# Transformer block on 8 cores: the prologue rearranged around an early silu, keys copied by GpSimd, other waits ahead of the adds, and a new program order

## What was changed

- ScalarE computes silu ahead of the roots of the layer norm, and then loads the table of exponential and logarithm.
- TensorE absorbs the query weights before it turns the first tiles. W_UQ is no longer repeated: three products per head write to three groups of partitions. Its weights (mla_qk) are loaded before x_rest. There are 13 + 8 + 4 warming matmuls instead of 8 + 6.
- The rotary part of the query weights is scaled in stages of its own (wq_rope, wq_rope_low).
- GpSimd copies the upper part of the keys from k1 to k2; ScalarE had written both from PSUM.
- An add (sum_up) waits for the add before first, and then, for k > 0, only for the exponentials of the tile that it adds.
- All positions in AT and all banks in BANKS are drawn anew. The gain of layer 0 goes ahead of the last adds, as do all four rope stages; the products for bias, absorb and mod_rows move.

The positions of the prologue's stages and a few others, then the code. Lists of new numbers are left out, as are new semaphores.

```diff
 AT = dict(
...
-    silu=(6.50,),
-    mod_cols=(6.75,),
-    thrice=(8.50,),
-    absorb_q=(9.39,),
-    wq_hi=(13.14,),
-    k_three=(18.07,),
-    rows_out=(40.18,),
-    values=(16.58,),
-    gate_output=(62.79,),
-    gate_down=(82.12,),
-    root=(5.50, 9.24),
-    down_q=(13.53, 14.02),
-    down_k=(14.51, 15.71),
-    k_hi=(16.37, 17.48),
-    k_two=(16.96, 18.59),
-    mod_rows=(38.73, 39.35),
-    gate=(43.24, 57.11),
-    absorb=(21.42, 24.38),
-    bias=(21.94, 22.99),
-    gain_up=(103.82, 158.56),
-    turn1=(7.70, 8.40, 12.89),
-    rope=(27.75, 29.60, 31.45, 105.47),
+    silu=(7.43,),
+    mod_cols=(7.74,),
+    wq_rope=(15.54,),
+    wq_rope_low=(16.87,),
+    absorb_q=(9.71,),
+    wq_hi=(17.32,),
+    k_three=(19.61,),
+    rows_out=(22.43,),
+    values=(25.35,),
+    gate_output=(47.05,),
+    gate_down=(85.78,),
+    root=(9.21, 13.28),
+    down_q=(14.35, 14.84),
+    down_k=(13.49, 17.95),
+    k_hi=(14.57, 19.03),
+    k_two=(15.31, 19.77),
+    mod_rows=(20.26, 21.60),
+    gate=(38.88, 43.76),
+    absorb=(22.57, 23.59),
+    bias=(16.90, 18.81),
+    gain_up=(74.66, 183.74),
+    turn1=(11.69, 12.38, 15.76),
+    rope=(31.45, 33.30, 35.15, 37.00),
...
-READERS = dict(turn1=1, mod_cols=1, absorb_q=2, down_q=2, down_k=2, mod_rows=1, values=1, absorb=1, bias=1, shift=1, query=2, pair=1, rows=1, scores=1, values_of=1,
+READERS = dict(turn1=1, mod_cols=1, absorb_q=2, down_q=2, down_k=1, mod_rows=1, values=1, absorb=1, bias=1, shift=1, query=2, pair=1, rows=1, scores=1, values_of=1,

...
@@ -567,11 +569,12 @@
 
         @block.tensor
         def _(pe):
+            pe.wait_ge(ones_set, 1)
+            keep_warm(pe, g, banks[0].data, 13)
+
             def modulation_columns():
                 bank = use["mod_cols", 0]
                 bank.wait_free(pe)
-                pe.wait_ge(ones_set, 1)
-                keep_warm(pe, g, bank.data, 8)
                 pe.wait_ge(early_in, 16)
                 pe.wait_ge(silu_done, 1)
                 for i in range(2):
@@ -582,7 +585,7 @@
                 bank = use["turn1", j]
                 bank.wait_free(pe)
                 if j == 0:
-                    keep_warm(pe, g, bank.data, 6)
+                    keep_warm(pe, g, bank.data, 4)
                 for n, i in enumerate(TURNS[j]):
                     pe.wait_ge(xn_done, i + 1)
                     w = rows1(i).stop
@@ -593,12 +596,14 @@
             def absorb_q():
 
                 bank = use["absorb_q", 0]
-                pe.wait_ge(thrice, 1)
-                bank.wait_free(pe)
+                bank.wait_free(pe)
+                pe.wait_ge(early_in, 16)
+                keep_warm(pe, g, bank.data, 8)
+                pe.wait_ge(mla_qk_in, 16)
                 for h in range(H):
-                    pe.matmul(bank.data[0:SPLIT, h * DC:(h + 1) * DC], wuq3[:, h, :], wuk[:, h, :], start=True, stop=True)
-                for h in range(H):
-                    mm = pe.matmul(bank.data[0:DC, H * DC + h:H * DC + h + 1], wuk[:, h, :], wuq[:, h, DC:DC + 1], start=True, stop=True)
+                    for j in range(SPLIT // DC):
+                        pe.matmul(bank.data[j * DC:(j + 1) * DC, h * DC:(h + 1) * DC], wuq[:, h, 0:DC], wuk[:, h, :], start=True, stop=True)
+                    mm = pe.matmul(bank.data[SPLIT:P, h:h + 1], wuk[:, h, :], wuq[:, h, DC:DC + 1], start=True, stop=True)
                 mm.then_inc(bank.full, 1)
 
             def down_q(j):
@@ -659,6 +664,7 @@
                     use["query", u, j].wait_read(pe)
                 if u == 0:
                     pe.wait_ge(g.filled, FILLS)
+                    pe.wait_ge(k_two_done, 2)
                     for j in range(2):
                         use["down_k", j].wait_read(pe)
                 bank.wait_free(pe)
@@ -964,22 +970,20 @@
                 act.activation(hT_all[:, cols], bank.data[:, 0:cols.stop - cols.start], ACT.Identity, bias=mod_cols[:, 0:1],
                                scale=scale1[:, 0:1]).then_inc(bank.free, 1)
 
-            def repeat_weights():
-                act.wait_ge(mla_qk_in, 16)
-                act.activation(wuq3.rearrange("p h (n c) -> p h n c", c=DC), wuq[:, :, None, 0:DC].to_broadcast([P, H, SPLIT // DC, DC]),
-                               ACT.Identity).then_inc(thrice, 1)
+            def rope_weights():
+                act.wait_ge(rows_in, 32)
+                for c in (0, LAT):
+                    act.activation(g.bq[c + DC:c + LAT, :], bqr[c + DC:c + LAT, :], ACT.Identity, scale=QK_SCALE)
+                    act.activation(g.wq[:, :, c + DC:c + LAT], wqr, ACT.Identity, scale=QK_SCALE).then_inc(wq_rope_done, 1)
 
             def absorbed_q():
                 bank = use["absorb_q", 0]
                 bank.wait_full(act)
-                act.wait_ge(rows_in, 32)
                 for c in (0, LAT):
                     act.activation(g.wq[:, :, c:c + DC], bank.data[0:SPLIT, 0:H * DC].rearrange("p (h c) -> p h c", h=H),
-                                   ACT.Identity, scale=QK_SCALE)
-                    act.activation(g.wq[:, :, c + DC:c + LAT], wqr, ACT.Identity, scale=QK_SCALE)
+                                   ACT.Identity, scale=QK_SCALE).then_inc(wq_hi_done, 1)
                 for c in (0, LAT):
-                    act.activation(g.bq[c + DC:c + LAT, :], bqr[c + DC:c + LAT, :], ACT.Identity, scale=QK_SCALE)
-                    bias = act.activation(g.bq[c:c + DC, :], bank.data[0:DC, H * DC:H * DC + H], ACT.Identity, scale=QK_SCALE)
+                    bias = act.activation(g.bq[c:c + DC, :], bank.data[SPLIT:P, 0:H], ACT.Identity, scale=QK_SCALE)
                 bias.then_inc(bank.free, 1)
 
             def cq_hi(j):
@@ -992,11 +996,6 @@
                 bank = use["down_k", j]
                 bank.wait_full(act)
                 act.activation(g.k1[:, j * BANK:(j + 1) * BANK], bank.data[:, :], ACT.Identity, bias=ec("bkv")).then_inc(k_hi_done, 1)
-
-            def k_two(j):
-                bank = use["down_k", j]
-                bank.wait_full(act)
-                act.activation(g.k2[0:LAT, j * BANK:(j + 1) * BANK], bank.data[0:LAT, :], ACT.Identity, bias=ec("bkv")[0:LAT, :]).then_inc(bank.free, 1)
 
             def k_three():
 
@@ -1156,8 +1155,8 @@
                     if c == FC - 1 and grp is not GROUPS[-1]:
                         act.preload_act_table_set(EXP_LN)
 
...
@@ -1199,14 +1198,20 @@
                 dve.tensor_scalar(xn[rows1(i), i, :], x1(i), mv[rows1(i), i, 0:1], rstd1[rows1(i), i:i + 1],
                                   ALU.subtract, ALU.mult).then_inc(xn_done, 1)
 
+            def rope_weights_low():
+                for n, c in enumerate((0, LAT)):
+                    dve.wait_ge(wq_rope_done, n + 1)
+                    low = g.wq[2 * DC:SPLIT, :, c + DC:c + LAT]
+                    dve.scalar_tensor_tensor(out=low, in0=wqr[2 * DC:SPLIT], scalar=QK_SCALE, in1=low, op0=ALU.mult, op1=ALU.subtract)
+
             def query_weights():
 
                 bank = use["absorb_q", 0]
-                bank.wait_read(dve, but=1)
+                dve.wait_ge(wq_hi_done, 2)
                 for c in (0, LAT):
-                    for at, full in ((c, bank.data[2 * DC:SPLIT, 0:H * DC].rearrange("p (h c) -> p h c", h=H)), (c + DC, wqr[2 * DC:SPLIT])):
-                        low = g.wq[2 * DC:SPLIT, :, at:at + DC]
-                        last = dve.scalar_tensor_tensor(out=low, in0=full, scalar=QK_SCALE, in1=low, op0=ALU.mult, op1=ALU.subtract)
+                    low = g.wq[2 * DC:SPLIT, :, c:c + DC]
+                    last = dve.scalar_tensor_tensor(out=low, in0=bank.data[2 * DC:SPLIT, 0:H * DC].rearrange("p (h c) -> p h c", h=H), scalar=QK_SCALE,
+                                                    in1=low, op0=ALU.mult, op1=ALU.subtract)
                 last.then_inc(bank.free, 1)
 
             def cq_low(j):
@@ -1219,7 +1224,7 @@
             def k_low(j):
 
                 bank, cols = use["down_k", j], slice(j * BANK, (j + 1) * BANK)
-                bank.wait_read(dve, but=1)
+                dve.wait_ge((k_hi_done, k_three_done)[j], 1)
                 low = g.k1[LAT:P, cols]
                 dve.scalar_tensor_tensor(out=low, in0=bank.data[LAT:P, :], scalar=ec("bkv")[LAT:P, :], in1=low,
                                          op0=ALU.add, op1=ALU.subtract).then_inc(bank.free, 1)
@@ -1449,7 +1454,7 @@
                 y = bank.data[0:w, 0:len(grp.tiles) * D].rearrange("p (t d) -> p t d", d=D)
                 dve.tensor_tensor(rows[0:w, tiles, :], rows[0:w, tiles, :], y, ALU.add).then_inc(bank.free, 1)
 
...
@@ -1471,6 +1476,12 @@
                     for i, n in enumerate(("qs", "ks")):
                         pool.tensor_scalar(gain[:, l, i, :], g.ffn_col(l, n), (LOC_SCALE, 1.0)[i], None, ALU.mult).then_inc(gain_done, 1)
                 pool.wait_ge(gain_done, 2 * DEPTH)
+
+            def k_two(j):
+
+                cols = slice(j * BANK, (j + 1) * BANK)
+                pool.wait_ge(k_hi_done, j + 1)
```

(147 more changed lines are left out.)

146 lines of the change are left out of this document (57 added, 89 removed), and 30 rows, old and new, of tables (exps, reduce, scores, values_of).

## What the kernel has to compute

```python
mod = (silu(c) @ wmod).reshape(B, 6, 1, D)        # sa, ca, ga, sb, cb, gb; ga and gb kept away from 0
h = layernorm(x) * (1 + ca) + sa
# latent attention
c_q, c_kv = h @ W_DQ + b_DQ, h @ W_DKV + b_DKV
q = concat(c_q @ W_UQ + b_UQ, c_q @ W_QR + b_QR)   # per head 128 + 32
k = concat(c_kv @ W_UK + b_UK, h @ W_KR + b_KR)
o = softmax(q k^T / sqrt(160)) (c_kv @ W_UV + b_UV)
x = x + ga * (o @ W_O + b_O)
h = layernorm(x) * (1 + cb) + sb
for l in range(2):                                 # local transformer
    q, k, v = split(shift_token(h) @ wqkv[l]); q, k = rotary(l2norm(q) * qs, l2norm(k) * ks)
    h = h + local_attention(q, k, v) @ wo[l]
    a, g = split((layernorm(shift_token(h)) * lg + lb) @ w1[l] + b1[l])
    h = h + (a * gelu(g)) @ w2[l] + b2[l]
x = x + gb * h
```

## The kernel as it stood

| | |
|---|---|
| median of 3 runs | 273.83 us (273.62 to 274.26) |
| profiled execution | 274.94 us |
| its slowest core, span | 273.2 us |
| all cores, span | 269.4 to 273.2 us |
| PE, DVE, ACT, POOL busy | 241.8, 192.6, 154.4, 150.9 us |
| first query product / first reduction / first exponential | 28.8 / 30.7 / 42.0 us |
| GpSimd's adds, first start to last end | 45.2 to 122.7 us |

### Its profile

How to read it: one execution, slowest core, us unless ns; L and a number is a source line. 1 busy time by engine, 2 the same in 40 slices (tenths; PEclk the granted TensorE clock), 3 DMA queues, 4 the chain that set the end, 5 groups by cost and what they waited for, 6 DMA issues and landing times.

```text
span 273.2 us, 7720 instructions; the slowest of 8 cores (269.4 to 273.2 us)
## 1 busy us (share of the span) xinstructions
PE 241.8 (89%) x2833; PEld 165.2 (60%) x2833; DVE 192.6 (71%) x469; ACT 154.4 (57%) x326; POOL 150.9 (55%) x163
## 2 busy tenths in 40 slices
PE   5099879989899999979599898999989998899993
PEld 5096645546455555548347666776676686567792
DVE  0443898999999996535698999376658898834331
ACT  0656525666675665640245775854386965692262
POOL 8100543868978899994466875452515467444010
PEclk9999998999999999999989999999999999999996
DMA  6898000000000000000003101000001022010000
GB/s 147 201 309 290 20 1 0 2 4 2 2 1 2 2 4 0 2 4 2 0 0 82 37 7 39 23 2 0 4 0 41 2 61 62 1 23 2 1 20 24
DMA packets 3902, 9.76 MB, mean 36 GB/s; under 512 B 647, under 2 KB 1451, under 8 KB 3610
## 3 DMA queue, kind: packets, MB, share of 16 engines
q1 hardware_dynamic: 3722, 8.94, 12.2%
q10 hardware_dynamic: 144, 0.33, 0.4%
HBM read 6.57 MB, written 0.30 MB: 25 GB/s over the span
## 4 chain that ended last, share of the span: by engine, by line
PE 48%; DVE 18%; POOL 8%; issue 7%; ACT 4%; DVEq 0%; POOLq 0%; ACTq 0%
PE bank L781 8%; POOL third L1516 8%; PE bank L857 4%; PE bank L667 4%; PE bank L910 3%; PE bank L668 3%; PE bank L679 3%; DVE max_part L1236 3%; PE bank L922 3%; PE bank L639 2%; PE bank L874 2%; DVE first L1365 2%; PE bank L832 2%; PE bank L791 2%; DVE local_neg_max L1391 1%
## 5 line engine op out<-in xcount | busy, mean ns | idle before, releaser
L1031 ACT ACTIVATE second<-bank 128x464 f32<-128x464 f32 x80 | 40.6, 559 | 27.1 <-PE bank L668 18.5
L1236 DVE TENSOR_REDUCE max_part<-bank 116x1 f32<-116x512 f32 x80 | 49.7, 675 | 1.8 <-PE bank L639 1.7
L1516 POOL TENSOR_TENSOR third<-third,second 128x580 f32<-128x580 f32 x28 | 39.8, 1421 | 5.2 <-POOL third L1516 3.6
L1532 POOL TENSOR_TENSOR first<-first 128x512 f32<-128x512 f32 (+1 forms) x20 | 25.3, 1271 | 18.2 <-DVE first L1365 18.2
L667 PE MATMUL bank<-q,k 128*128 128x464 f16 (+1 forms) x128 | 31.0, 293 | 1.6 <-DVE max_part L1236 0.8
L781 PE MATMUL bank<-ffn,rows_hT 128*128 128x512 f32 (+1 forms) x60 | 31.7, 638 | 0.7 <-DVE rows_hT L1350 0.5
L668 PE MATMUL bank<-q,k 128*128 128x464 f16 (+1 forms) x128 | 30.7, 292 | 0.0
L1516 POOL TENSOR_TENSOR third<-second 128x580 f32<-128x580 f32 x16 | 22.9, 1428 | 14.0 <-ACT second L1031 12.2
L1539 POOL TENSOR_TENSOR first<-first,local_rinv 128x512 f32<-128x512 f32 (+1 forms) x20 | 20.6, 1044 | 9.8 <-DVE local_rinv L1386 9.3
L1546 POOL TENSOR_TENSOR local_diag<-mask,local_neg_max 128x256 bf16<-128x256 bf16 (+1 forms) x20 | 12.1, 613 | 22.6 <-DVE local_neg_max L1391 22.6
L679 PE MATMUL bank<-second,val 128*32 128x145 f32 x512 | 20.4, 291 | 0.5 <-ACT second L1031 0.4
(11 more groups left out here) (191 smaller groups left out, 538.2 us busy)
## 6 DMA issues: line engine op xcount, KB each, us to landing
ffn<-in_ffn SPq DMA_DIRECT2D x2, 1668.0 KB, 18.7
v_cross<-v_own SPq DMA_DIRECT2D x18, 130.0 KB, 2.2
mla_vo<-in_mla_vo SPq DMA_DIRECT2D x1, 644.0 KB, 8.8
first<-in_rope SPq DMA_DIRECT2D x1, 640.0 KB, 19.8
early<-in_early ACTq DMA_DIRECT2D x1, 321.5 KB, 6.7
x<-in_x_own SPq DMA_DIRECT2D x1, 320.0 KB, 6.5
first<-in_mla_qk SPq DMA_DIRECT2D x1, 260.0 KB, 9.7
wmod<-in_wmod SPq DMA_DIRECT2D x1, 256.0 KB, 7.3
```

What stands on the lines that cost most here:

```text
L1031: act.activation(out, of, ACT.Exp).then_inc(bank.free, 1)
L1236: dve.tensor_reduce(max_part[0:T, u % 2, t, j:j + 1], bank.data[0:T, :], AX.X, ALU.max, negate=True).then_inc(bank.free, 1)
L1516: pool.tensor_tensor(sums[:, u % 2, n, :], before, probs[:, part[k + 1], :], ALU.add).then_inc(sum_step, 1)
L1532: pool.tensor_tensor(both, both, flat(rot_sin[0:t.w, t.two, i]), ALU.add).then_inc(added[i], 1)
```

## Expected

TensorE's order bounds the prologue, then GpSimd's adds from about 60 to 122.7 us. First query 4 us earlier, less 1.5 (gain of layer 0) and 1.5 (waits), plus 1.3 for redrawn order: -2.3 us, 271.5 us, between 267.5 and 276.0.

## Timing with the edit

The kernel after takes 264.77 us (264.57 to 266.25), the kernel before beside it 273.73 us (273.62 to 274.26).

What follows compares the result with a forecast made beforehand.

Steps and rivals of the forecast that it cites:

- the redrawn order: Attention and the two layers behind it: the new order gives another 1.3 us, with a spread of 2 either way.
- The step on silu: Prologue, ScalarE: silu first spares a root its separate table, about 1.3 us, and transposes start nearer to 15 than 17.15.
- The step on the absorbing: Prologue, TensorE: absorbing query weights before the transposes takes 3.6 us off the path, less about 2 us for the bias product.
- the products of the bias: Prologue, TensorE: the bias product moves ahead of the queries and costs about 2 us.
- The step from the query to the adds: First query to first add: no term of its own; the first query's gain of about 4 us was carried on whole.
- The step on the waits: GpSimd's adds: some 88 waits now follow the wait for the add before; at most 3.1 us lost, 1.5 counted.
- GpSimd sets the end of attention: From about 60 to 122.7 us GpSimd bounds the kernel, its adds of 1.41 us following each other with 0.17 us between.
- The gain of layer 0: GpSimd: its 1.47 us now come before the last of the 44 adds instead of behind it, counted as 1.5 us lost.
- The copies of the keys: GpSimd: the copies moved onto it fill idle time.

## Review

### Why the prediction missed: the direction was right, the size was not

The prediction gave 271.5 us with a range of 267.5 to 276.0; the kernel took 264.77, and 273.73 before. It had attention end 1 us earlier and gave 1.3 us more to the redrawn order. In the traces the last of GpSimd's adds ends 7.2 us earlier (122.7 to 115.5 us), and the two local layers take 2.9 us less.

**The main cause is silu's place on ScalarE.** Before, ScalarE reached silu only at 13.26 us, behind two table loads for the roots and one of its own, each 1.28 us, while its input had landed by about 7.4 us (issued at 0.72, 6.7 us to landing). From the trace of before:

```profile
8.83 1.28 ACT L949 ACT_TABLE_LOAD   x1 [8.83 <-DVE mv L1182]
10.12 0.30 ACT L949 ACTIVATE lnv<-mv,eps 128x5 f32<-128x5 f32 x1
10.44 1.28 ACT L951 ACT_TABLE_LOAD   x1
...
13.26 0.20 ACT L941 ACTIVATE silu_c<-early 128x1 f32<-128x1 f32 x1
```

TensorE's first real product needs silu, and the next warming matmuls, the transposes and the absorbing of the query weights all stand behind that product in its order. With silu moved first and nothing else changed, the kernel before took 269.45 us, 1.7% less than beside it (4.7 us of the 9.0), its first query came 5.9 us earlier and its first add 4.4 us. With silu moved back and the rest of the change kept, it took 271.62 us, a ratio of 0.988 where the whole change has 0.968 (5.5 us), and its first add came 7.9 us later and its last 8.0. On the median of the eight cores silu alone brings the first add from 43.6 to 37.9 us, and the whole change to 39.2: at the first add the rest of the rearranged prologue only pays for what the new order costs behind it. The rest of the gain lies along the adds (3.1 us) and in the local layers.

**The step on silu failed in its size.** It counted one spared table load, 1.3 us, and took the transposes to start near 15 us instead of 17.15. With silu alone moved they started at 11.09, 6.1 us earlier, and silu itself 6.1 us earlier, at 7.19. Three loads no longer stand on the way to silu: the two for the roots, since logarithm and exponential share the table that is now loaded behind silu, and silu's own, which is loaded at 1.16 us, before its data is there; the roots themselves no longer stand on it either. In the whole change the transposes start at 13.28, as more warming and the absorbing were put ahead of them. The page of the Trainium skill "ScalarE: Activation LUTs", in "What ACT_TABLE_LOAD costs", measures a load at about 1283 ns; the trace agrees with 1.28 us. That page adds a drain of about 1380 ns to each, and here the trace does not agree: before, the load that began at 8.83 us ended at 10.11, and the logarithm began at 10.12. In its section "Table sets: the hidden batching unit" the Trainium skill's page gives one load for a logarithm and an exponential after it, as they have a set in common. Before, the trace shows two, at 8.83 and 10.44 us; with the common set loaded by hand ahead of them, there is none between them.

**The step on the absorbing had the wrong reason.** It took the whole block of 3.6 us off the path by its new place. The block still stands ahead of the transposes in TensorE's order, but it shrank. A product is recorded as two passes. 48 passes of 32 rows for the wide products, with 16 narrow ones between them, took 1.0 us on the slowest core at a mean granted clock of 0.57, and 0.7 us on cores that had 1.00. 16 passes of 96 rows and 16 narrow ones took 3.6 us before at 1.00, and 3.8 us with the old form put back at the new place and the rest of the change kept. That run took 269.22 us, 3.3 us more than the change by the ratios. In the trace of the change a new set of four passes starts every 0.05 to 0.07 us, though each pass lasts 0.19 to 0.28: products on different groups of columns run beside each other. The Trainium skill's page "TensorEngine Tiling (Array Packing)" says under "Key Properties" that tiles work independently, and by that the trace agrees. The step also charged 2 us for the products of the bias, which now stand ahead of the first query; they take 2.1 us there (1.08 and 1.05). It left out that the product of the latent values, 1.87 us, moved the other way, from ahead of the first query to behind it. Together, the first query came 7.8 us earlier, and not 4.

**The step from the query to the adds was missing.** The prediction let the whole gain of the prologue arrive at the first add. That the first add came 4.1 us earlier, close to the 4 predicted, is two errors that cancel: 7.8 us won, 3.7 lost. From the first query to the first add it takes 20.1 us instead of 16.4, and 20.0 to 20.6 on the slowest core of every run with the new order, whatever was changed ahead of it; with silu moved back the query came at the old 28.8 us and the add at 49.0 instead of 45.2. In that stretch TensorE's granted clock is low for longer. The stretches of before and then of after (start and end, length, busy us of PE, its weight loads, DVE, ACT and POOL, then granted clock, DMA share, GB/s):

```profile
35.00:40.00 5.00, 3.44 (x30) 2.23 (x26) 4.61 (x10) 1.58 (x4) 2.05 (x4) 1.00 0.01 2
40.00:45.00 5.00, 4.75 (x30) 2.34 (x28) 4.42 (x9) 2.84 (x7) 0.00 (x0) 0.66 0.00 0
```

```profile
25.00:30.00 5.00, 4.26 (x34) 2.68 (x33) 5.00 (x10) 1.34 (x4) 2.88 (x7) 0.92 0.02 10
30.00:35.00 5.00, 4.63 (x29) 3.85 (x29) 4.55 (x10) 0.81 (x2) 5.00 (x9) 0.50 0.01 3
35.00:40.00 5.00, 5.00 (x22) 2.13 (x23) 2.89 (x6) 2.77 (x5) 0.73 (x2) 0.55 0.00 0
```

0.50 is the lower of its two levels, 1.2 GHz; in the 5 us at whose end it fell TensorE had been busy for 4.26. In 35 to 40 us TensorE was busy all the time and VectorE only 2.89 us: it waited for score products.

The cores of one run did not all have the same clock there, and this shows what the clock takes of the 3.7 us. The time at the lower level is an estimate from the mean clock of the stretch, as twice the missing share of its length:

| kernel and cores (before has the old order, after the new) | clock, first query to first add | of that at the lower level | length |
|---|---|---|---|
| before, seven cores; before with silu moved first, four cores | 0.90 | 3.3 us | 16.4 us |
| before with silu moved first, two cores | 0.79 | 7.0 us | 16.6 us |
| before, one core; before with silu moved first, two cores | 0.71 to 0.72 | 10.2 to 10.4 us | 17.9 to 18.2 us |
| after, all eight cores | 0.73 to 0.75 | 10.2 to 10.4 us | 19.2 to 20.6 us |

So with the old order, the same time at the lower level costs 1.5 to 1.8 us; the other 2 us or so of the 3.7 go with the new order itself. Which of the moved stages costs them stays open.

**The step on the waits had the wrong sign.** It took satisfied waits behind the deciding one to cost 0.035 us each, from the 0.39 us ahead of a joining reduction on VectorE with eleven waits, and charged 1.5 us, up to 3.1. That reduction has ten waits for the first head, and the one that decides, for VectorE's own last reduction, is the fifth of them; so the 0.39 us hold waits on both sides of it and the cost of the own wait too. The gap between two adds fell instead, from 0.17 to 0.08 us. In the changed kernel with the own wait put last in the same new set it was 0.14 to 0.17 us; with the old waits put back 0.17. A wait for the engine's own unfinished add is cheapest in front, and three or four satisfied ones behind it cost 0.02 us at most. In the trace the old waits lengthen the stretch of the adds from 74.4 to 76.4 us, so the term is +2.0 us of gain in place of 1.5 us of loss. In the time of the whole kernel this part was not resolved (ratio 0.969, 0.963 to 0.974, against 0.968).

**The redrawn order was given too little.** All of it, in attention and behind it, was put at 1.3 us. With the old waits the adds take 76.4 us from first to last, against 77.5 before, although the gain of layer 0 with its 1.47 us now stands among them; so by the traces the order of attention is worth 1.1 + 1.5 = 2.6 us along the adds, where it cost about 2 ahead of them. In the local layers it is worth 2.9 us on the slowest cores and 1.7 on the median ones.

**What held.** GpSimd sets the end of attention: in every run the first modulated row comes 10.1 us behind the last add, and where the first add was moved by 7.9 us, the last moved by 8.0. The gain of layer 0 does stand among the adds now, with its 1.47 us. The copies of the keys do fill idle time of GpSimd: the first, 0.78 us, starts after 8.26 us without work. The redrawn order of the local layers helped: the stretch behind the first modulated row is 136.7 to 137.8 us on the slowest cores of the runs with the new order and 139.2 to 140.4 with the old. Together: 4.1 us at the first add, 3.1 along the adds, 2.9 behind them are the 10.1 us between the two profiled spans, of which the medians show 9.0.

### What to carry to other kernels

Look up what the first product on TensorE waits for, and follow that one chain back through the other engines' order, table loads included; where everything else stands behind it in program order, each microsecond counts in full as far as the engine that sets the end of the stage. Put an activation whose table no one else shares first, so that its load falls into the time in which the data is still on the way. In a chain of operations that each wait for the one before on the same engine, put that wait first; with it in front, one wait behind it and three or four made a difference of 0.02 us at most here, behind others it paid to have few.

### What was not expected of the hardware

- The gap between two dependent adds on GpSimd depends on where the wait for the own add stands among several: first 0.08 to 0.10 us, behind one other 0.14, behind three or four 0.17, with adds of 1.41 us. That only the number of waits counts is ruled out by the first adds of a part: they have four or five in the kernel after too, at 0.08 to 0.10 us.
- Matmuls of 32 output rows on three groups, with a narrow one on the fourth, passed at 16 ns a pass (64 in 1.0 us) in 32-bit floats at a granted clock of 0.57, and at 12 ns (64 in 0.7 us) at 1.00; those of 96 rows took 0.17 us each at 1.00.
- A longer stay at the lower clock cost much less than its length: with the same order of attention, 7.0 us of it (an estimate from the mean granted clock) instead of 3.3 lengthened the way from the first query to the first add by 0.2 us, and 10.3 us of it by 1.5 to 1.8.
